# Four neighbouring tokens per partition in a pre-norm attention and mixture-of-experts kernel

## The chip, the cores and the metric

The kernel runs on one core of a Trainium2 chip. The metric is the device time of one execution in microseconds (us); the median of three runs of the kernel before is 660.56 us (660.55 to 660.78). A difference of 0.2% (1.3 us) is about what a measurement of this kernel can tell from none.

## What is computed

The input is `x`, 8 sequences of 512 tokens with 128 channels, all float32. A transformer layer is applied: causal attention with 16 heads of 8 channels, then a mixture of 8 experts with two experts chosen per token.

```python
x = x + attention(layernorm(x))          # qkv = x @ W_qkv.T + b; 16 heads, causal softmax; proj
xf = layernorm(x)                        # 4096 tokens
top_vals, top_idx = top_k(xf @ Wg, 2)
comb = one_hot(top_idx) * softmax(top_vals) * alpha
for e in range(8):
    a = gelu(layernorm(xf, ln_w[e], ln_b[e]) @ fc1_w[e] + fc1_b[e])    # 128 -> 512
    out += (a @ fc2_w[e] + fc2_b[e]) * comb[:, e]                      # 512 -> 128
x = x + out
```

## The kernel before

Five instruction streams (TensorE, ScalarE, VectorE, GpSimd and the sync engine SP, which issues nearly all DMAs) walk one common list of stages, written out by hand in tables (`FRONT`, `BACK`, `GROUP`, `ROUTE`, `LATE`): each engine runs its own part of every stage in that order and waits on semaphores. `B` = 8 sequences ("batches"), `T` = 512 tokens, `P` = 128 partitions, `NT` = T / P = 4 token tiles.

A batch is loaded by `load_x` (L424) into `xt`, with one token per partition and four tokens, 128 apart, in one partition: token 128 n + p lies in partition p, slot n. The layer norm makes `xn` in the same layout. TensorE transposes its four tiles into one PSUM bank, `misc`, and ScalarE copies the bank to `xnT`, channels on partitions and 512 tokens along the row (stage `xnT`, `turn_xn`, `copy_misc`, L712). From `xnT` TensorE makes q, k (L567) and v (L572). Attention runs in units of up to 512 score columns: a first pass for the row maxima (`pass1`, L587 and L591, reduced by VectorE at L842), a second pass for transposed scores (`pass2`, L608), exponentials on ScalarE (L741), the causal cut on GpSimd (L1113), and the product with v (L623). There are 44 units per batch; each engine's work for the neighbouring batches is placed between them.

The attention output comes back through DRAM as `onT`, channels by tokens. `project_out` (stage `proj`, L638) takes each 128 columns of `onT` as TensorE's weights and gives back 128 tokens by 128 channels in `misc`; VectorE adds it to `xt` (L866). All of these share the one bank `misc`: a stage may write it only when the stage before it in the list has been read. In the steady state the order on TensorE is: transposes of `xn` for batch b + 3, one unit, `proj` of batch b, one unit, q of batch b + 3. So `proj` waits until ScalarE has copied `xnT`.

Routing then ranks tokens per expert; `dispatch` (L1096) scatters each token's normed row, with its number and gate, to a place in `z_dram`. The token number is an integer taken from `token_ids` (L1074). 39 tiles of 256 rows are loaded (`z_in`) with the weights of their expert (`w_in`, 516 KB each, rows of 4128 bytes), pass through `fc1` and `fc2`, and are scattered by token number to `y_dram` (L1143), which holds the two results of a token next to each other, 1 KB per token.

At the end SP waits for the last scatter and issues eight loads of result pairs, `y_in` (L512, 512 KB each), and then eight stores of the output (L517, 256 KB each); `sum_y` on VectorE takes one batch after the other, adding the pair (L1010) and then `xt` (L1012). A store waits for its sum.

Of the kernel before, what the change touches and what calls it, by code (L numbers as in the profile page):

```python
# [10 lines left out]
ACT = mybir.ActivationFunctionType  # L11
AX = mybir.AxisListType

P = 128
# [45 lines left out]
def build(nc, x, wqT, wkT, wvT, bq, bk, bv, wpT, bp, wg, alpha, wpack, out):  # L60
    B, T, C = x.shape
# [4 lines left out]
    NT = T // P  # L66
# [12 lines left out]
    for b in range(1, B):  # L79
        n = NG * UNITS * (b - 1)  # L80
# [123 lines left out]
    with ExitStack() as ctx:  # L204
# [187 lines left out]
        def wait_filled(eng, stage):  # L392
            wait(eng, s_fill, misc_no[stage] + 1)
# [28 lines left out]
        def _(sp):  # L422
            def load_x(b):
                sp.dma_start(xt[:, NT * b:NT * b + NT, :],  # L424
                             x[b].rearrange("(n p) c -> p n c", p=P)).then_inc(s_x[b], 16)

            load_x(0)
            for i, w in enumerate((wqT, wkT, wvT)):
# [80 lines left out]
            def load_y(b):  # L509
                for i in range(TILES - Y_RING, TILES):  # L510
                    wait_added(sp, i)
                sp.dma_start(y_in[:, b, :, :], y_dram[2 * T * b:2 * T * b + 2 * T, :]  # L512
                             .rearrange("(n p j) c -> p n (j c)", p=P, j=2)).then_inc(s_yin[b], 16)

            def store_out(b):
                wait(sp, s_sum, b + 1)
                sp.dma_start(out[b].rearrange("(n p) c -> p n c", p=P), xt[:, NT * b:NT * b + NT, :])\  # L517
                  .then_inc(s_out, 16)

            def load_tile(i):  # L520
# [25 lines left out]
        def _(pe):  # L546
# [86 lines left out]
            def project_out(b):  # L633
                claim(("proj", b))
                wait(pe, s_on, b + 1)
                pe.wait_ge(s_wp, 32)
                for n in range(NT):
                    mm = pe.matmul(misc[:, n * P:n * P + P], onT[:, n * P:n * P + P], wp_s[:, :],  # L638
                                   start=True, stop=True)
                mm.then_inc(s_fill, 1)  # L640

# [66 lines left out]
        @block.scalar  # L708
        def _(act):
            def copy_misc(stage, dst):  # L710
                wait_filled(act, stage)
                act.activation(dst, misc[:, :], ACT.Copy).then_inc(s_free, 1)  # L712

            def turn_xn(b):
                copy_misc(("xnT", b), xnT[:, :])

            def biased(b, i, name):
                wait_filled(act, (name, b))
                if b > 0:
                    wait(act, s_split, split_no[("split", b - 1, i, 3)] + 1)  # L720
                act.activation(qk32[:, i, :], misc[:, :], ACT.Identity, bias=bqk_s[:, i:i + 1]).then_inc(s_free, 1)

            def split(b, i, step):

                if step == 0 and b > 0:
                    for half in range(2):
                        act.wait_ge(s_stack[i][(b - 1) % 2][half], 16 * PRODUCTS * ((b - 1) // 2 + 1))
                if step == 0:
                    wait(act, s_free, misc_no[(("q", b), ("k", b))[i]] + 1)
                if step % 2 == 0:  # L730
                    wait(act, s_split, split_no[("split", b, i, step)])
                    act.activation(parts[:, i, step // 2, :], qk32[:, i, :], ACT.Copy).then_inc(s_split, 1)  # L732

            def pass2(n):
                slot = slot_no[("pass2", n)] % SLOTS
                wait(act, s_pass2, n + 1)
                if n >= P_RING:
                    old_g, old_u = divmod(n - P_RING, UNITS)
                    row = NT - UNIT[old_u][0]
                    wait(act, s_pv, NT * old_g + PV_ORDER.index(row) + 1)  # L740
                act.activation(probs_of(n), columns(n, slot), ACT.Exp, scale=SCALE).then_inc(s_exp, 1)  # L741

            def pv_out(g):
                wait(act, s_pv, NT * (g + 1))
                wait(act, s_ostore[g % 2], 16 * (g // 2))
                act.activation(oT[:, g % 2, :], acc_bank[:, :], ACT.Copy).then_inc(s_pvout, 1)

            def copy_z(b):
                wait(act, s_z, b + 1)
                act.activation(z[:, b % 2, 1, :, 0:C], z[:, b % 2, 0, :, 0:C], ACT.Copy).then_inc(s_copy, 1)  # L750

            def turn_z(i):
                wait(act, s_tz, i + 1)
                act.wait_ge(s_win[i % W_RING], 16 * (i // W_RING + 1))
                wait(act, s_h, NK * (i - 1))
                act.activation(hdnT[:, i % 2, :], half(slots[:, NK, :], i), ACT.Identity, scale=aux(i, 0), bias=aux(i, 1))\  # L756
                   .then_inc(s_hdn, 1)

            def fc1(i):
                wait(act, s_y, i - 1)  # L760
                for k in range(NK):
                    wait(act, s_h, NK * i + k + 1)
                    act.activation(hidden[:, i % 2, k, :], half(slots[:, k, :], i), ACT.Gelu_apprx_tanh, bias=aux(i, 2 + k))\  # L763
                       .then_inc(s_gelu, 1)

            walk({"xnT": turn_xn, "q": lambda b: biased(b, 0, "q"), "k": lambda b: biased(b, 1, "k"),
                  "split": split, "pass2": pass2, "pv_out": pv_out,
                  "xfT": lambda b: copy_misc(("xfT", b), xfT[:, :]),
                  "r_copy": copy_z, "turn_z": turn_z, "fc1": fc1})
# [252 lines left out]
        def _(pool):  # L1022
            steps = [0]

            def link(ins):

                ins.then_inc(s_pool, 1)
                steps[0] += 1
                pool.wait_ge(s_pool, steps[0])
# [41 lines left out]
            def init_experts():  # L1071
                link(pool.iota(ids_i[:, :], pattern=[[0, 2 * NT], [1, E]], base=0, channel_multiplier=0))
                link(pool.tensor_copy(expert_ids[:, :, :].rearrange("p n e -> p (n e)"), ids_i[:, :]))
                link(pool.iota(token_ids[:, :, :], pattern=[[1, 2], [2 * P, B * NT]], base=0, channel_multiplier=2))  # L1074
                link(pool.iota(steps_i[:, :], pattern=[[TILE, CAP // TILE]], base=0, channel_multiplier=0))
                link(pool.tensor_copy(multiples[:, :], steps_i[:, :]))
                link(pool.iota(tiles_i[:, :], pattern=[[1, TILES]], base=0, channel_multiplier=0))
                link(pool.tensor_copy(tiles_f[:, :], tiles_i[:, :]))
                link(pool.iota(steps_i[:, 0:E], pattern=[[REGION, E]], base=0, channel_multiplier=0))
                link(pool.tensor_copy(region[:, :], steps_i[:, 0:E]))  # L1080
                link(pool.memset(upto[:, :, :], 1.0))
                pool.affine_select(out=upto[:, :, :], in_=upto[:, :, :], compare_op=ALU.is_ge, fill=0.0, base=0,
                                   pattern=[[1, E], [-1, E]], channel_multiplier=0).then_inc(s_ids, 1)
# [105 lines left out]
```

## Time and profile before

| | before |
|---|---|
| median of three runs | 660.56 us |
| the profiled execution, its time | 662.75 us |
| the profiled execution, its span | 660.9 us |
| TensorE busy | 79% of the span |
| VectorE / ScalarE / GpSimd busy | 59% / 49% / 57% |
| moved by DMA | 71.38 MB, 108 GB/s on average |

The span is the stretch that the trace covers; the time of an execution also has what lies around it, here 1.85 us. The kernel has four parts that can be told apart by their stretches of the span: a start with no overlap (0 to 29.6 us), attention (to some 440 us), the experts (to 638 us), and the final loads, sums and stores (to 660.9 us).

### The profile page before, as it was taken

Reading aid. Unit: us, or ns where it says so; the run is one execution under the profiler, and the core shown is the slowest. Engines: PE = TensorE matmul, PEld = TensorE weight load, DVE = VectorE, ACT = ScalarE, POOL = GpSimd, SP = SyncE. Lnnn points to the kernel's source line nnn. Section 1 sums busy time; section 2 is a strip of 40 time slices with the busy share of each in tenths; the row PEclk is TensorE's granted clock in tenths of the full one; section 3 lists DMA queues with packets and bytes.
Section 4 is the critical chain, followed back from the end, with each engine's and each line's share of the span. In section 5 each row is a group of like instructions: output and inputs, shape, how many; then the busy total and the mean of one; then the engine's idle time right before and its main releaser. Section 6 shows DMA issues by size and latency. Waiting matters only on the chain.

```text
span 660.9 us, 11909 instructions
## 1 busy us (share of the span) xinstructions
PE 521.8 (79%) x3532; PEld 313.2 (47%) x3564; DVE 387.0 (59%) x1141; ACT 323.6 (49%) x653; POOL 378.2 (57%) x724
## 2 busy tenths in 40 slices
PE   3366989978888878889888998658687799999940
PEld 1233434434434434434434443226475588888830
DVE  3384856869768878868868888741165122222216
ACT  2023665655565565565564666615142355555510
POOL 7452564475785785785785685921646454445530
PEclk9986989989889999989999999967777999999985
DMA  2546035143234234234235211216444566576529
GB/s 61 66 60 85 27 69 111 53 91 74 73 70 107 73 62 115 74 59 119 73 56 86 73 50 53 79 47 218 136 132 135 189 215 190 184 222 184 167 66 316
DMA packets 56021, 71.38 MB, mean 108 GB/s; under 512 B 11150, under 2 KB 42738, under 8 KB 55958
## 3 DMA queue, kind: packets, MB, share of 16 engines
q1 hardware_dynamic: 51414, 62.09, 36.4%
q0 software_dynamic: 4544, 8.54, 3.8%
q8 instruction: 29, 0.48, 0.3%
q14 instruction: 34, 0.28, 0.2%
HBM read 37.03 MB, written 21.40 MB: 88 GB/s over the span
## 4 chain that ended last, share of the span: by engine, by line
PE 40%; POOL 17%; DVE 16%; issue 9%; DMA 8%; SPq 5%; another core or an unknown queue 2%; ACT 2%; POOLq 0%; DVEq 0%; ACTq 0%
PE slots L682 9%; PE acc_bank L691 9%; DVE row_max L842 5%; PE acc_bank L623 5%; POOL probs L1113 5%; PE slots L608 4%; PE slots L591 4%; POOL z_dram L1096 4%; DMA stack_q<-max_rows 3%; POOL qk L1105 2%; PE slots L587 2%; SPq L451 2%; POOL rstd L1051 1%; DMA y_in<-y_dram 1%
## 5 line engine op out<-in xcount | busy, mean ns | idle before, releaser
L842 DVE TENSOR_REDUCE row_max<-slots 128x1 f32<-128x512 f32 (+3 forms) x352 | 210.3, 634 | 65.4 <-PE slots L591 63.0
L741 ACT ACTIVATE probs<-slots 128x512 f32<-128x512 f32 (+1 forms) x352 | 183.8, 561 | 115.1 <-PE slots L608 109.2
L1113 POOL TENSOR_SCALAR_AFFINE_SELECT probs<-probs 128x128 f32<-128x128 f32 (+2 forms) x352 | 119.8, 350 | 110.6 <-ACT probs L741 106.2
L608 PE MATMUL slots<-stack_q,stack_k 128*128 128x512 bf16 (+1 forms) x509 | 129.4, 311 | 29.7 <-ACT probs L741 15.3
L591 PE MATMUL slots<-stack_k,stack_q 125*128 125x256 bf16 (+3 forms) x512 | 133.1, 315 | 1.9 <-issue 0.4
L1143 POOL DMA_INDIRECT y_dram<-y,z_in x78 | 76.2, 977 | 93.6 <-DVE y L1004 77.1
L763 ACT ACTIVATE hidden<-slots,w_in 128x256 f32<-128x256 f32 x156 | 67.3, 473 | 85.7 <-PE slots L682 49.5
L623 PE MATMUL acc_bank<-probs,v 128*32 128x512 f32 (+3 forms) x1024 | 98.9, 461 | 1.7 <-POOL probs L1113 1.7
L587 PE MATMUL slots<-causal,ident_b 128*128 128x128 bf16 (+2 forms) x323 | 78.6, 243 | 21.6 <-DMA stack_k<-parts 11.1
L682 PE MATMUL slots<-hdnT,w_in 128*128 128x256 f32 x312 | 80.1, 403 | 6.5 <-ACT hdnT L756 2.7
L691 PE MATMUL acc_bank<-hidden,w_in 128*128 128x256 f32 x312 | 79.1, 395 | 5.0 <-issue 4.3
L587 PEld LDWEIGHTS slots<-causal,ident_b 128*128 128x128 bf16 x352 | 35.9, 102 | 98.8 <-DVE row_max L842 60.6
L1096 POOL DMA_INDIRECT z_dram<-z,pos x64 | 64.2, 1004 | 17.7 <-issue 17.7
L608 PEld LDWEIGHTS slots<-stack_q,stack_k 128*128 128x128 bf16 x512 | 48.3, 103 | 51.7 <-ACT probs L741 23.2
L682 PEld LDWEIGHTS slots<-hdnT,w_in 128*128 128x128 f32 x312 | 62.9, 204 | 17.6 <-DMA w_in<-in_wpack 4.6
L691 PEld LDWEIGHTS acc_bank<-hidden,w_in 128*128 128x128 f32 x312 | 57.9, 197 | 13.8 <-issue 6.3
L591 PEld LDWEIGHTS slots<-stack_k,stack_q 125*128 125x128 bf16 x512 | 49.3, 101 | 24.6 <-issue 9.3
L1004 DVE TENSOR_TENSOR y<-slots,z_in 128x256 f32<-128x256 f32 x39 | 16.5, 424 | 74.2 <-issue 39.8
L998 DVE TENSOR_SCALAR yT<-acc_bank,w_in 128x256 f32<-128x256 f32 x39 | 18.9, 484 | 59.3 <-PE acc_bank L691 44.4
L623 PEld LDWEIGHTS acc_bank<-probs,v 128*32 128x32 f32 x1024 | 21.0, 110 | 35.9 <-issue 20.1
L732 ACT ACTIVATE parts<-qk 128x512 bf16<-128x512 f32 x32 | 20.1, 629 | 31.8 <-POOL qk L1105 29.2
L1051 POOL TENSOR_TENSOR rstd<-var_eps,minus_half 128x4 f32<-128x4 f32 x24 | 24.9, 1040 | 17.0 <-DVE var_eps L797 16.1
(141 smaller groups left out, 506.6 us busy)
## 6 DMA issues: line engine op xcount, KB each, us to landing
w_in<-in_wpack SPq DMA_DIRECT2D x39, 516.0 KB
o_dram<-oT SPq DMA_DIRECT2D x32, 256.0 KB, 2.0
stack_q<-parts SPq DMA_DIRECT2D x96, 64.0 KB
stack_k<-parts SPq DMA_DIRECT2D x96, 64.0 KB
z_in<-z_dram SPq DMA_DIRECT2D x39, 132.0 KB
y_in<-y_dram SPq DMA_DIRECT2D x8, 512.0 KB, 7.6
xt<-in_x SPq DMA_DIRECT2D x8, 256.0 KB, 4.2
onT<-o_dram SPq DMA_DIRECT2D x8, 256.0 KB, 3.3
```

What stands on the lines that cost most here:

```text
L587: pe.matmul(cols[:, :, w - P:w], ident_b[:, :], causal[:, 0:len(heads), :], start=True, stop=False, skip_group_check=True)
L591: mm = pe.matmul(cols[:, i, :], q[0:K1, hh, blk * P:blk * P + P], k[0:K1, hh, 0:w], start=False, stop=True, skip_group_check=True)
L608: mm = pe.matmul(cols[:, i, :], k[0:K2, hh, blk * P:blk * P + P], q[0:K2, hh, blk * P:T], start=True, stop=True)
L623: mm = pe.matmul(acc_bank[32 * h:32 * h + 32, row * P:T], v1[:, b % 2, row, HPG * hg + h, :], p, start=(row == 0), stop=(row == PV_ORDER[- ...
L682: pe.matmul(half(slots[:, k, :], i), weights(i)[:, k * P:k * P + P], hdnT[:, i % 2, :], start=True, stop=True)\
L691: mm = pe.matmul(half(acc_bank[:, :], i), weights(i)[:, F + k * C:F + k * C + C], hidden[:, i % 2, k, :], start=k == 0, stop=k == NK - 1)
L741: act.activation(probs_of(n), columns(n, slot), ACT.Exp, scale=SCALE).then_inc(s_exp, 1)
L763: act.activation(hidden[:, i % 2, k, :], half(slots[:, k, :], i), ACT.Gelu_apprx_tanh, bias=aux(i, 2 + k))\
L842: dve.tensor_reduce(row_max[:, g % 2, heads[0]:heads[-1] + 1, w // P - 1], columns(n, slot), AX.X, ALU.max)\
L1096: pool.indirect_dma_start(out=z_dram[:, :], out_offset=bass.IndirectOffsetOnAxis(ap=pos[:, b % 2, i:i + 1], axis=0), in_=z[:, b % 2, j, n, ...
L1113: pool.affine_select(out=diag, in_=diag, compare_op=ALU.is_ge, fill=0.0, base=0, pattern=[[0, len(heads)], [1, P]], channel_multiplier=-1) ...
L1143: pool.indirect_dma_start(out=y_dram[:, :], out_offset=bass.IndirectOffsetOnAxis(ap=z_in[:, i % Z_RING, n, ID:ID + 1].bitcast(U32), axis=0 ...
```

## The change

Outside attention, partition p now holds tokens 4 p to 4 p + 3 instead of tokens p, 128 + p, 256 + p and 384 + p. The parts of the code that see the layout follow:

- `load_x` and `store_out` move 2 KB per partition in one piece, where it was four pieces of 512 bytes; the load of result pairs moves 4 KB per partition in one piece, where it was four of 1 KB.
- The transposed `xn` has its tokens in the new order, but attention needs them in sequence. ScalarE's copy of `misc` to `xnT` therefore reads 128 columns in a row and writes them 4 elements (16 bytes) apart.
- `project_out` must give back tokens in the new order, so its weights are every fourth column of `onT`, 16 bytes apart, in place of 128 neighbouring ones.
- `token_ids` counts in the new order.

Every engine issues the same instructions in the same order as before, with the same waits; only the access patterns of these six differ.

```diff
-                             x[b].rearrange("(n p) c -> p n c", p=P)).then_inc(s_x[b], 16)
+                             x[b].rearrange("(p n) c -> p n c", p=P)).then_inc(s_x[b], 16)
...
                 sp.dma_start(y_in[:, b, :, :], y_dram[2 * T * b:2 * T * b + 2 * T, :]
-                             .rearrange("(n p j) c -> p n (j c)", p=P, j=2)).then_inc(s_yin[b], 16)
+                             .rearrange("(p n j) c -> p n (j c)", p=P, j=2)).then_inc(s_yin[b], 16)
...
-                sp.dma_start(out[b].rearrange("(n p) c -> p n c", p=P), xt[:, NT * b:NT * b + NT, :])\
+                sp.dma_start(out[b].rearrange("(p n) c -> p n c", p=P), xt[:, NT * b:NT * b + NT, :])\
...
-                    mm = pe.matmul(misc[:, n * P:n * P + P], onT[:, n * P:n * P + P], wp_s[:, :],
+                    mm = pe.matmul(misc[:, n * P:n * P + P], onT[:, n:T:NT], wp_s[:, :],
...
             def turn_xn(b):
-                copy_misc(("xnT", b), xnT[:, :])
+
+                wait_filled(act, ("xnT", b))
+                act.activation(xnT[:, :].rearrange("c (p n) -> c n p", n=NT), misc[:, :].rearrange("c (n p) -> c n p", n=NT),
+                               ACT.Copy).then_inc(s_free, 1)
...
-                link(pool.iota(token_ids[:, :, :], pattern=[[1, 2], [2 * P, B * NT]], base=0, channel_multiplier=2))
+                link(pool.iota(token_ids[:, :, :], pattern=[[1, 2], [2 * T, B], [2, NT]], base=0, channel_multiplier=2 * NT))
```

## Rows read from the trace of the kernel before

**Rows 1.** The page's first part: busy us, share of span, instructions of each engine.

```profile
PE 521.8 (79%) x3532; PEld 313.2 (47%) x3564; DVE 387.0 (59%) x1141; ACT 323.6 (49%) x653; POOL 378.2 (57%) x724
```

**Rows 2.** Stretches of the span: length, busy us per engine, TensorE clock, DMA share, GB/s.

```profile
227.00:277.00 50.00, 42.04 (x345) 20.20 (x350) 39.94 (x125) 29.08 (x57) 35.92 (x78) 1.00 0.35 84
...
638.00:660.90 22.90, 0.00 (x0) 0.00 (x0) 11.04 (x16) 0.00 (x0) 0.72 (x1) 0.51 0.86 275
```

**Rows 3.** Chain that ended last, first 30 us: start us, length us, what.

```profile
1.73 3.47 DVE stack_q L783
...
10.10 0.61 ACT xnT L712
...
22.00 7.46 DMA stack_k<-parts
```

**Rows 4.** The same chain, third batch of attention.

```profile
125.80 0.60 ACT xnT L712
...
126.45 1.16 PE misc L638 x8
```

**Rows 5.** Timeline, 222 to 236 us: start, length, engine, instruction, idle time before.

```profile
226.99 0.66 PE L554 MATMUL misc<-ident,xn 128*128 128x128 f32 x4 [1.58 <-DVE max_rows L850]
...
227.69 0.60 ACT L712 ACTIVATE xnT<-misc 128x512 f32<-128x512 f32 x1 [2.11 <-PE misc L554]
...
228.34 1.16 PE L638 MATMUL misc<-wp_s,onT 128*128 128x128 f32 x8 [0.19 <-ACT xnT L712]
...
230.19 0.60 ACT L741 ACTIVATE probs<-slots 128x512 f32<-128x512 f32 x1 [1.03 <-PE slots L608]
...
230.85 0.41 POOL L1113 TENSOR_SCALAR_AFFINE_SELECT probs<-probs 128x256 f32<-128x256 f32 x1 [1.69 <-ACT probs L741]
```

**Rows 6.** Waits, 25 to 440 us: who for whom, us in total, times, longest.

```profile
PE misc L638 <- ACT xnT L712: 1.0, 5, 0.2
```

**Rows 7.** Timeline of the end.

```profile
639.92 7.19 SPq L512 DMA_DIRECT2D y_in<-y_dram  x8
643.72 0.69 DVE L1010 TENSOR_TENSOR pair<-y_in 128x512 f32<-128x512 f32 x1 [8.01 <-DMA y_in<-y_dram]
...
647.17 9.45 SPq L517 DMA_DIRECT2D out<-xt  x8
...
655.31 0.69 DVE L1012 TENSOR_TENSOR xt<-pair,xt 128x512 f32<-128x512 f32 x1
```

**Rows 8.** Stretches of 1 us, columns as in rows 2 (last: GB/s).

```profile
641.00:642.00 1.00, 0.00 (x0) 0.00 (x0) 0.00 (x0) 0.00 (x0) 0.00 (x0) 0.50 0.75 250
643.00:644.00 1.00, 0.00 (x0) 0.00 (x0) 0.28 (x1) 0.00 (x0) 0.00 (x0) 0.50 1.08 383
...
658.00:659.00 1.00, 0.00 (x0) 0.00 (x0) 0.00 (x0) 0.00 (x0) 0.00 (x0) 0.50 1.15 344
...
618.00:619.00 1.00, 1.00 (x7) 0.87 (x6) 0.09 (x1) 0.00 (x0) 0.62 (x1) 1.00 1.00 405
```

**Rows 9.** DMA issues: what, count, KB each, median us from issue to landing.

```profile
o_dram<-oT SPq DMA_DIRECT2D x32, 256.0 KB, 2.0
...
out<-xt SPq DMA_DIRECT2D x8, 256.0 KB, 4.9
```

**Rows 10.** GpSimd fills by form: count, busy us, mean ns of one, idle before.

```profile
L1068 POOL MEMSET v<- 128x128 f32 x1 | 0.3, 313 | 0.1
...
L1033 POOL MEMSET ident<- 128x128 f32 x1 | 0.2, 204 | 0.1
...
L1087 POOL MEMSET z<- 128x32 f32 x1 | 0.1, 126 | 0.1
```

**Rows 11.** ScalarE by form, columns as in rows 10.

```profile
L741 ACT ACTIVATE probs<-slots 128x384 f32<-128x384 f32 x128 | 60.5, 491 | 51.8 <-PE slots L608 50.3 <-PE acc_bank L623 0.7 <-issue 0.5
...
L712 ACT ACTIVATE xnT<-misc 128x512 f32<-128x512 f32 x8 | 4.8, 597 | 35.8 <-PE misc L554 35.8
```

**Rows 12.** Weight loads of L638: ns shortest/median/longest, first and last start us.

```profile
L638 PEld LDWEIGHTS misc<-wp_s,onT x64: 186/192/338, 126.5 to 466.2; 128*128 128x128 f32 x64
```

## The prediction, made before the changed kernel ran

> **What bounds the kernel now.** I read the page's busy times first: TensorE leads with 79% of the span and no engine is full [rows 1], so stages have to be looked at singly. The stretches show two that matter here. In a steady stretch of attention, 50 us per batch, TensorE is busy 42 us, VectorE 40, GpSimd 36, and the DMA engines 35% [rows 2]: four engines pass work round, and DMA is not short. At the end, 22.9 us, TensorE does nothing and DMA moves 22.9 us x 275 GB/s = 6.3 MB [rows 2], which is the eight loads and eight stores (8 x 768 KB). So larger pieces can only pay at the end.
>
> Next the chain that ended last. At the start it runs through a fill on VectorE that ends at 5.20 us, not through the load of `x`; then through ScalarE's copy to `xnT`, and later through a DMA between two SBUF tensors that the change leaves alone [rows 3]. In the third batch it runs through the copy to `xnT` and right on through `proj` [rows 4]. The timeline of a later batch shows why: TensorE waits 1.58 us for VectorE, transposes `xn`, waits again for ScalarE's copy, and does `proj` in 1.16 us; only then come the scores for which ScalarE waited 1.03 us, and the exponential for which GpSimd waited 1.69 us [rows 5]. During this passage everybody stands still for whoever is in it. TensorE waits for that copy before `proj` in five of the batches [rows 6]. So the two compute instructions that the change touches lie on the path in those five, and the copy also in the first batch.
>
> **The end, part by part.** SP issues the first load at 639.92 us, data flow from about 641, VectorE starts at 643.72, and its last sum ends at 655.31 + 0.69 = 656.0; the span ends 4.9 us later [rows 7]. SP needs 7.19 us to issue eight loads and only then begins with the stores [rows 7], whose data queue behind the loads. DMA runs at 344 GB/s when only 512-byte stores are left, and at 250 to 383 GB/s with 1 KB loads [rows 8]. What do pieces of 4 KB reach? The expert weights move in rows of 4128 bytes, and a stretch with them shows 405 GB/s [rows 8]. I take that for the loads: 4.19 MB / 405 = 10.4 us. For 2 KB stores no stretch stands alone; the bounds are 344 (no gain: 6.1 us) and 405 (5.2 us), and I take the upper, since 2 KB is four times the present piece. All data at 344 take 6.29 MB / 344 = 18.3 us; after the change 15.5 us (16.4 with slow stores). Gain 2.8 us (1.9).
>
> VectorE could be late instead. It needs 11.04 us for its 16 sums [rows 2]. If the first pair lands 0.4 us earlier (512 KB at 405 instead of some 300 GB/s), at 643.3, the last sum ends by 654.7 with small gaps. A store of 256 KB in rows of 2 KB into an idle queue lands 2.0 us after issue (`o_dram`), against 4.9 us for the output now [rows 9]: 656.7, and half a microsecond to the end: 657.2. That would be a gain of 3.7 us, so the data set the end, not VectorE, by about 1 us. I take 2.8 us, with ends 1.9 and 3.7.
>
> **Loads of x.** The first lands while VectorE still fills a tensor [rows 3]; the other seven are started more than a batch ahead of their use, and a shorter transfer on engines that are 35% busy frees nobody. If the cover of the fill were gone, the first would be worth a few tenths of a microsecond. Taken as zero. The order of `token_ids` changes values only: the same instructions, the same count of rows per expert, rows of the same size to other places. Zero, with nothing in the trace that sets another price.
>
> **The copy to xnT.** It takes 597 ns now, and 128 columns more or less cost about (597 - 491) / 128 = 0.83 ns each [rows 11]. No row shows ScalarE writing single elements apart. Lower bound: nothing. The nearest row is on GpSimd: a fill of 128 elements, each 128 bytes from the next, takes 313 ns where 128 neighbouring elements take 204, so 0.85 ns more per element, double the price; 32 elements in separated pairs take 126 ns, with no such addition (from those to the 128 neighbours it is 78 ns over 96 elements, 0.81 ns each) [rows 10]. At that price the copy takes 512 x 0.85 = 0.44 us more, 1.03 us. I take it: it is the only write of lone elements that the trace has. Exposed: once at the start [rows 3], five times ahead of `proj` [rows 6], and about 0.3 us for the two batches that have no `proj` behind the copy: 6 x 0.44 + 0.3 = 2.9 us. Bounds 0 and 2.9.
>
> The Trainium skill ("Advanced Engine Details and Errata", SBUF Cachelines) speaks against this change: lines are 16 bytes, and at least two hits on a line are needed to hide the access, else there is a penalty. Lone elements slower and pairs not [rows 10] agree with it; by the rule the copy and the weight load both pay, and a sum with both is the first rival's.
>
> **The weight loads of proj.** Each takes 192 ns [rows 12], 8 per batch, 145 ns from one to the next (1.16 us / 8) [rows 5]. The trace has no TensorE read of columns apart. Lower bound: nothing, if the float32 load is paced by the array. Upper: 128 x 0.85 = 109 ns more per load, 0.87 us per batch if all of it shows. I take nothing, since the only dear row is a write on another engine; this is the weakest choice.
>
> **Sum.** -2.8 + 2.9 + 0 = +0.1: the profiled execution (span 660.9, time 662.75 us) would stay at 662.85; on the median, 660.7 us. If the stall moves as described, what is late next is still the same passage, 0.44 us later.
>
> **Rivals.**
> *The weights pay as well: slower.* If TensorE's reads cost what GpSimd's lone writes do, a load takes 301 ns and the spacing grows in proportion, 145 to 227 ns: 0.66 us per batch, in the five batches whose passage everybody waits for [rows 5, 6]: 3.3 us, 664.0 us. All eight batches unhidden would be 8 x 0.87 = 7 us, 667.7. For it: both are reached through the same memory. Against: a different port, and a read. It decides from 35 ns per load on.
>
> *Nothing pays: faster.* If lone writes at a step of 16 bytes cost ScalarE nothing, only the end is left: 660.56 - 2.8 = 657.8 us (656.9 to 658.7). For it: the dear fill [rows 10] is on another engine and steps 128 bytes, not 16.
>
> *The end doesn't move.* If 344 GB/s [rows 8] is a limit of the memory whatever the piece, the change keeps its costs alone: 660.56 + 2.9 = 663.5 us. For it: the rate is the same to 1% through the stores' last microseconds. Against: 383 and 405 GB/s elsewhere [rows 8].
>
> **How the numbers follow.** Forecast (copy doubled, weights free, end 2.8 us shorter), 660.7 us: 0.34, with an own range of 659.5 to 661.6. Nothing pays, 657.8: 0.31. Weights pay too, 664.0: 0.28. End unmoved, 663.5: 0.07. Something within 0.2% (1.3 us, about what a measurement can tell from no change, so 659.3 to 661.9) is nearly all of the forecast, 0.29 after what leaks to either side. Faster: 0.31 and a little of the forecast, 0.35. Slower: 0.28 + 0.07 and a little, 0.36. Signs are mixed, so the range reaches to both rivals: from 657.0 (a few hundredths of the case without prices lie below) to 665.0 (the dearer third of the weights' case lies above).
>
> **What would show it.** The group of the `xnT` copy: near 1.03 us, or 0.60. The group of `proj`'s weight loads: 192 ns, or 300; and the length of eight of its matmuls, 1.16 us or 1.8. TensorE's wait for the copy ahead of `proj`: 0.19 us each, or 0.6. At the end, the stretches of 1 us near 400 GB/s in place of 344, and SP done with eight load issues after some 4 us rather than 7.19. I am wrong if the copy stays at 0.60 us, if the weight loads grow by over 35 ns, if stores of 2 KB run no faster, or if a delay of 0.4 us in the passage is made up again before the next batch, in which case the costs vanish although the instructions got slower.

## The result and the profile after

The changed kernel takes 668.53 us at the median of ten runs (663.51 to 677.92), the kernel before 660.56 us (657.28 to 663.95). The ratio is 1.012, with a 95% interval of 1.0081 to 1.0159: **slower by 1.2%**, some 8 us. The forecast was 660.7 us, and its range ended at 665.0. One of the ten, 677.92 us, was a slow execution and is left out of the ratio. The profiled execution after took 666.1 us, less than most of the ten; its span is 664.3 us (660.9 before).

The busy times hardly moved (against [rows 1], where TensorE had 521.8 us and ScalarE 323.6): 

```profile
PE 521.9 (79%) x3532; PEld 317.6 (48%) x3564; DVE 386.2 (58%) x1141; ACT 326.3 (49%) x653; POOL 379.5 (57%) x724
```

Only the weight loads (+4.4 us) and ScalarE (+2.7 us) show something. The groups by shape say where; columns are shortest/median/longest duration in ns, then first and last start:

```profile
L638 PEld LDWEIGHTS misc<-wp_s,onT x64: 307/330/332, 127.4 to 473.1; 128*128 128x128 f32 x64
L638 PE MATMUL misc<-wp_s,onT x64: 331/397/603, 127.4 to 473.2; 128*128 128x128 f32 x64
...
L717 ACT ACTIVATE xnT<-misc x8: 1068/1080/1084, 10.1 to 331.9; 128x512 f32<-128x512 f32 x8
```

The copy to `xnT` grew from 597 to 1080 ns [rows 11], a weight load of `proj` from 192 to 330 ns [rows 12]. The timeline of the passage that [rows 5] shows of before (start, length, engine, instruction, idle time ahead of it):

```profile
228.78 0.66 PE L554 MATMUL misc<-ident,xn 128*128 128x128 f32 x4 [1.61 <-DVE max_rows L853]
...
229.47 1.08 ACT L717 ACTIVATE xnT<-misc 128x512 f32<-128x512 f32 x1 [2.14 <-PE misc L554]
...
230.60 2.13 PE L638 MATMUL misc<-wp_s,onT 128*128 128x128 f32 x8 [0.68 <-ACT xnT L717]
...
233.44 0.60 ACT L744 ACTIVATE probs<-slots 128x512 f32<-128x512 f32 x1 [2.09 <-PE slots L608]
...
234.10 0.41 POOL L1116 TENSOR_SCALAR_AFFINE_SELECT probs<-probs 128x256 f32<-128x256 f32 x1 [2.87 <-ACT probs L744]
```

Eight matmuls of `proj` take 2.13 us where they took 1.16, and TensorE waits 0.68 us for the copy where it waited 0.19. Behind them ScalarE waits 2.09 us (1.03 before) and GpSimd 2.87 (1.69): of the 1.45 us that the two add here, 1.06 and 1.18 us show in the waits. But there is a third row, which the prediction had not looked at. Waits, before and then after (who for whom, us in total, times, longest):

```profile
PE slots L608 <- DMA stack_q<-max_rows: 14.3, 5, 9.4
```

```profile
PE slots L608 <- DMA stack_q<-max_rows: 21.5, 11, 9.4
...
DVE xt L869 <- PE misc L638: 14.9, 7, 2.6
...
PE misc L638 <- ACT xnT L717: 2.9, 5, 0.7
```

TensorE's scores wait 7.2 us more for a small transfer, `max_rows`, that the change doesn't touch.

The end, with what [rows 7] showed of before:

```profile
643.99 4.26 SPq L512 DMA_DIRECT2D y_in<-y_dram  x8
647.48 0.69 DVE L1013 TENSOR_TENSOR pair<-y_in 128x512 f32<-128x512 f32 x1 [7.72 <-DMA y_in<-y_dram]
...
648.93 11.65 SPq L517 DMA_DIRECT2D out<-xt  x8
...
651.73 0.69 DVE L1013 TENSOR_TENSOR pair<-y_in 128x512 f32<-128x512 f32 x1 [1.50 <-DMA y_in<-y_dram]
...
657.47 0.69 DVE L1013 TENSOR_TENSOR pair<-y_in 128x512 f32<-128x512 f32 x1 [0.34 <-DMA y_in<-y_dram]
...
659.53 0.69 DVE L1015 TENSOR_TENSOR xt<-pair,xt 128x512 f32<-128x512 f32 x1
```

SP issues the loads in 4.26 us (7.19 before). VectorE's last sum (L1015) ends at 660.22, 4.1 us ahead of the span's end. Stretches of 1 us (last column GB/s), against [rows 8]:

```profile
646.00:647.00 1.00, 0.00 (x0) 0.00 (x0) 0.00 (x0) 0.00 (x0) 0.00 (x0) 0.50 0.92 344
...
655.00:656.00 1.00, 0.00 (x0) 0.00 (x0) 0.97 (x3) 0.00 (x0) 0.00 (x0) 0.50 1.00 352
657.00:658.00 1.00, 0.00 (x0) 0.00 (x0) 0.66 (x2) 0.00 (x0) 0.00 (x0) 0.50 1.03 397
658.00:659.00 1.00, 0.00 (x0) 0.00 (x0) 0.97 (x3) 0.00 (x0) 0.00 (x0) 0.50 1.07 412
```

The 2 KB stores run at some 400 GB/s; in the full stretches from 646 to 657 us, with loads in them, the rate goes from 242 to 426. From the first load's issue to the span's end this execution needs 20.31 us, before 20.98.

So the pair of profiles divides like this: TensorE's last scores (L608) end 7.3 us later (441.56 for 434.30), the stretch from there to the first load of y is 3.2 us shorter (202.4 for 205.6), and the end is 0.7 us shorter. The middle stretch takes anything from 200.2 to 205.6 us in the eighteen profiles of this case, whatever parts they have, so its 3.2 us say nothing of the change; the loss arises in attention.

### The profile page after: what moved, and what is told of

Same layout as the page of the kernel before. It is cut to its first block, busy times and chain, and to the rows that moved or that the text cites. A ratio compares the mean times of both kernels' runs of the same rounds, so it can differ in the third digit from the quotient of the medians.

```text
span 664.3 us, 11909 instructions
## 1 busy us (share of the span) xinstructions
PE 521.9 (79%) x3532; PEld 317.6 (48%) x3564; DVE 386.2 (58%) x1141; ACT 326.3 (49%) x653; POOL 379.5 (57%) x724
## 4 chain that ended last, share of the span: by engine, by line
PE 44%; POOL 15%; DVE 14%; DMA 10%; issue 9%; SPq 3%; ACT 3%; another core or an unknown queue 3%; POOLq 0%; ACTq 0%; DVEq 0%
PE acc_bank L691 10%; PE slots L682 10%; DMA stack_q<-max_rows 5%; PE acc_bank L623 5%; PE slots L608 5%; PE slots L591 4%; DVE row_max L845 4%; POOL probs L1116 4%; POOL z_dram L1099 3%; POOL qk L1108 2%; SPq L451 2%; PE slots L587 2%; PE misc L554 2%; DMA y_in<-y_dram 2%
## 5 line engine op out<-in xcount | busy, mean ns | idle before, releaser
L608 PE MATMUL slots<-stack_q,stack_k 128*128 128x512 bf16 (+1 forms) x509 | 128.0, 307 | 36.9 <-DMA stack_q<-max_rows 21.5
L591 PE MATMUL slots<-stack_k,stack_q 125*128 125x256 bf16 (+3 forms) x512 | 131.0, 310 | 1.8 <-issue 0.2
L623 PE MATMUL acc_bank<-probs,v 128*32 128x512 f32 (+3 forms) x1024 | 96.1, 448 | 0.9 <-POOL probs L1116 0.9
L587 PE MATMUL slots<-causal,ident_b 128*128 128x128 bf16 (+2 forms) x323 | 78.2, 242 | 18.7 <-DMA stack_k<-parts 11.1
L608 PEld LDWEIGHTS slots<-stack_q,stack_k 128*128 128x128 bf16 x512 | 47.1, 100 | 59.5 <-issue 28.3
L1001 DVE TENSOR_SCALAR yT<-acc_bank,w_in 128x256 f32<-128x256 f32 x39 | 18.9, 484 | 59.2 <-PE acc_bank L691 45.5
```

Source lines behind the costliest of these rows:

```text
L587: pe.matmul(cols[:, :, w - P:w], ident_b[:, :], causal[:, 0:len(heads), :], start=True, stop=False, skip_group_check=True)
L591: mm = pe.matmul(cols[:, i, :], q[0:K1, hh, blk * P:blk * P + P], k[0:K1, hh, 0:w], start=False, stop=True, skip_group_check=True)
L608: mm = pe.matmul(cols[:, i, :], k[0:K2, hh, blk * P:blk * P + P], q[0:K2, hh, blk * P:T], start=True, stop=True)
L623: mm = pe.matmul(acc_bank[32 * h:32 * h + 32, row * P:T], v1[:, b % 2, row, HPG * hg + h, :], p, start=(row == 0), stop=(row == PV_ORDER[- ...
```

## The experiments

Ratios are to runs of the kernel before on the same chip. Their intervals are ±0.3 to 0.7%, coarser than the 0.2% taken ahead of the result, so single pairs tell little apart; what counts is several runs with the same part, and the rows. plain_weights, plain_copy, plain_both, stores_large and x_large leave out the matching half of a reordering, so that their output pairs tokens wrongly. In plain_weights, plain_copy and x_large that happens ahead of the routing, and the experts get other rows; the stretch from the last scores to the first load of y, 200.9 to 202.8 us in these three, lies within the spread of the rest.

### The four parts

**The row order and the large loads of y alone**, on the kernel before:

```diff
-                             .rearrange("(n p j) c -> p n (j c)", p=P, j=2)).then_inc(s_yin[b], 16)
+                             .rearrange("(p n j) c -> p n (j c)", p=P, j=2)).then_inc(s_yin[b], 16)
-                link(pool.iota(token_ids[:, :, :], pattern=[[1, 2], [2 * P, B * NT]], base=0, channel_multiplier=2))
+                link(pool.iota(token_ids[:, :, :], pattern=[[1, 2], [2 * T, B], [2, NT]], base=0, channel_multiplier=2 * NT))
```

> The kernel before with one part of the change alone: the rows of y_dram are numbered so that a partition's four tokens (128 apart, as before) lie together, so only the result loads move in pieces of 4 KB; x and output keep pieces of 512 bytes, copy and weights read and write neighbours. Theory S (the two strided accesses cost the time): the copy stays at 597 ns, the weight loads at 192 ns, SP issues the first result load at 639.9 us as before, and the end is 0.5 to 2 us shorter: 658.5 to 660 us against 660.6 for before. Rival C (strides are covered; the time was lost to the token order, which changes where the rows of z_dram and y_dram lie and with it the expert stage): this kernel shares the new row order of y_dram, so it comes out 3 us or more slower than before.

Measured: 0.9995 (0.9962 to 1.0027). New token numbers and rows show no cost; a slower expert stage falls as a cause.

**The changed kernel without the stride in the weights**, then **with old `x` and a plain copy**:

```diff
-                    mm = pe.matmul(misc[:, n * P:n * P + P], onT[:, n:T:NT], wp_s[:, :],
+                    mm = pe.matmul(misc[:, n * P:n * P + P], onT[:, n * P:n * P + P], wp_s[:, :],
```

> The changed kernel with the weights of proj read as 128 neighbouring columns again, which gives proj's rows to other tokens. Theory S: loads fall from 330 to 192 ns, eight matmuls of proj from 2.13 to 1.16 us, that is 0.97 us per batch; five to seven of the eight batches show it, so 4.9 to 6.8 us less than the changed kernel. Rival C: the loads fall as well, but the time stays within 2 us of the changed kernel.

```diff
-                             x[b].rearrange("(p n) c -> p n c", p=P)).then_inc(s_x[b], 16)
+                             x[b].rearrange("(n p) c -> p n c", p=P)).then_inc(s_x[b], 16)
-                act.activation(xnT[:, :].rearrange("c (p n) -> c n p", n=NT), misc[:, :].rearrange("c (n p) -> c n p", n=NT),
+                act.activation(xnT[:, :], misc[:, :],
```

> The changed kernel with x loaded in the old layout (512-byte pieces) and the copy to xnT written to neighbours; the weights of proj stay apart and results and output stay in large pieces, so tokens are paired wrongly. Theory S: the copy falls from 1080 to 597 ns, TensorE's wait for it ahead of proj from 0.68 to 0.19 us; 0.48 us in five batches and at the start, and some in the second and third: about 3 us less than the changed kernel. Rival C: within 1 us of the changed kernel.

Measured: plain_weights 1.0052 (1.0014 to 1.009), loads at 192 ns; plain_copy 1.0059 (1.0027 to 1.009), copy at 597 ns. Either takes back about half of the loss, plain_copy with two parts at once, the copy and x.

**The larger pieces at the end alone**, which is the edit of y_rows and that of the stores (shown next) on the kernel before:

> Both of the above at once: the kernel before with large pieces for results and output only, tokens paired wrongly at the end. Theory S: attention as before (first result load issued at about 640 us), the end 0.7 to 2 us shorter, so 658.5 to 660 us, 8 to 10 us less than the changed kernel. Rival C: 3 us or more above before.

**The stores alone**:

```diff
-                sp.dma_start(out[b].rearrange("(n p) c -> p n c", p=P), xt[:, NT * b:NT * b + NT, :])\
+                sp.dma_start(out[b].rearrange("(p n) c -> p n c", p=P), xt[:, NT * b:NT * b + NT, :])\
```

> The kernel before with only the stores of the output in 2 KB pieces, while the loads of y stay at 1 KB; the output pairs tokens wrongly. y_rows (large loads, 512-byte stores) had 0.9995 and plain_both (both large) 0.9947. Theory T (the stores' rate sets the end): ratio 0.994 to 0.997, some 1.3 to 3 us less from the first load's issue to the span's end. Rival U (only both together help, because the loads must be issued early for the stores to start early): ratio 0.998 to 1.000.

Measured: plain_both 0.9947 (0.9916 to 0.9978), stores_large 0.9991 (0.9953 to 1.003). With y_rows at 0.9995, only both together show a gain. From the first load's issue to the span's end: 20.98, 22.62 and 21.60 us in the three profiles with small pieces at the end, 20.45 with large loads, 21.45 with large stores, and 19.66 at the mean of the thirteen profiles with both (19.06 to 20.39). That is 2.1 us less than 21.73, the mean of the first three. It is still a small difference for one profile: in the pair before and after it was 0.7.

### Which access pays

Four versions of the changed kernel put the strides elsewhere; all compute the same output. **The copy reads apart instead of writing apart** (read_apart):

```diff
-                act.activation(xnT[:, :].rearrange("c (p n) -> c n p", n=NT), misc[:, :].rearrange("c (n p) -> c n p", n=NT),
+                act.activation(xnT[:, :].rearrange("c (p n) -> c p n", n=NT), misc[:, :].rearrange("c (n p) -> c p n", n=NT),
```

> The changed kernel, but ScalarE's copy now reads its PSUM operand 16 bytes apart and writes xnT in neighbours; the output is the same. Theory W (it is the write of lone elements to SBUF that is dear): the copy is back near 0.60 us, TensorE's wait for it ahead of proj near 0.2 us each, and the kernel some 4 us faster than the changed one, a ratio to before near 1.006, as plain_copy had. Rival A (any access at a step of 16 bytes pays, read or write, SBUF or PSUM): the copy stays near 1.08 us and the ratio near 1.012.

**VectorE reads apart, so that the weights are neighbours** (dve_order; `proj` then reads `onT2`):

```diff
-                dve.tensor_tensor(onT[:, :], onT[:, :], o_inv[:, :], ALU.mult).then_inc(s_on, 1)
+                dve.tensor_tensor(onT2[:, :].rearrange("c (n p) -> c n p", n=NT), onT[:, :].rearrange("c (p n) -> c n p", n=NT),
+                                  o_inv[:, :].rearrange("c (p n) -> c n p", n=NT), ALU.mult).then_inc(s_on, 1)
```

> The changed kernel, but VectorE's multiplication by o_inv reads both operands 16 bytes apart and writes neighbours to a second tile, so that proj's weights are neighbours; the output is the same. Theory W (TensorE's weight load and ScalarE's write are dear, VectorE's read is not): loads 192 ns, proj eight in 1.16 us, the multiplication near 0.73 us as before, ratio near 1.005, as plain_weights had. Rival A (every engine pays for a step of 16 bytes): loads 192 ns as well, but the multiplication near 1.2 to 1.5 us; the path gets back 0.97 us per batch at proj and gives up to 0.7 us per batch at the multiplication, if that isn't covered by the copy to xnT ahead of proj: ratio 1.005 to 1.011.

**TensorE's transposes write apart in PSUM** (and the copy is plain), alone (turn_apart) and then with VectorE's edit (moved_both):

```diff
-                transpose_tiles(("xnT", b), xn)
+                for n in range(NT):
+                    mm = pe.transpose(misc[:, n:T:NT], xn[:, n, :], ident[:, :])
+                mm.then_inc(s_fill, 1)
```

> The changed kernel, but TensorE's transposes of xn write their results 16 bytes apart in PSUM, so that ScalarE's copy to xnT is neighbours on both sides; the output is the same. Theory W (a PSUM write of TensorE is paced by the array): the transposes' matmuls stay at 282 ns and the copy at 0.60 us, ratio near 1.006. Rival A (PSUM pays for the step too): the matmuls of the transposes grow by 109 ns or more each, four per batch one after the other, so 0.44 us per batch come back in another place and the ratio stays near 1.011.

> The changed kernel with both accesses moved: TensorE's transposes write 16 bytes apart in PSUM, VectorE's multiplication by o_inv reads 16 bytes apart; ScalarE's copy and proj's weight loads are neighbours; the output is the same. Theory W: all of the strides' price is gone and what the larger pieces give is left, a ratio near 0.995 to before, as plain_both had. Rival A: the prices are only moved, ratio 1.000 to 1.010. A third possibility, that plain_both's gain came from something else than the pieces: ratio 0.999 to 1.001 with the copy at 0.60 us and the loads at 192 ns.

Measured, by shape, columns as above: read_apart's copy, turn_apart's transposes, dve_order's multiplication.

```profile
L717 ACT ACTIVATE xnT<-misc x8: 597/597/597, 10.1 to 335.2; 128x512 f32<-128x512 f32 x8
```

```profile
L563 PE MATMUL misc<-ident,xn x32: 272/273/446, 9.0 to 331.2; 128*128 128x128 f32 x32
```

```profile
L864 DVE TENSOR_TENSOR onT<-onT,o_inv x8: 1082/1136/1153, 125.1 to 470.6; 128x512 f32<-128x512 f32 x8
```

ScalarE reads PSUM at a step of 16 bytes for nothing (597 ns in the kernel before as well), TensorE writes PSUM so for nothing (273 ns there as well), and VectorE pays for two SBUF reads of that step: 1136 ns for 733. So theory W was right of ScalarE and wrong of VectorE. The Trainium skill ("Advanced Engine Details and Errata", PSUM Cachelines) says that any access pattern in PSUM that isn't contiguous slows matmuls down significantly; these float32 transposes don't agree with it (272/273 ns either way), and the measurement decides here. The Trainium skill's rule for SBUF, cited in the prediction, agrees with all three dear accesses: ScalarE's write (597 to 1080 ns), TensorE's weight load (192 to 330), VectorE's read (733 to 1136).

The times: read_apart 1.0104 (1.006 to 1.0149), turn_apart 1.007 (1.0024 to 1.0117), dve_order 1.0101 (1.0053 to 1.0148), moved_both 1.0082 (1.0033 to 1.0132). read_apart got its copy back but not the time, 1.0104 where 1.006 had been expected; its interval just reaches that. moved_both was the surprise: both strides gone from the copy and the weights, the larger pieces kept, and still 0.8% slower, where plain_both had been 0.5% faster. VectorE's 0.4 us per batch, 3.2 us if all of it shows, doesn't make up these 1.3%, some 9 us.

### The third cost: the load of x

plain_both and moved_both differ by x in 2 KB pieces and by VectorE's dearer multiplication; this section follows the first, and read_both below divides the two. Around 298 to 309 us SP starts the same issues in both, shifted by 0.83 us and alike to 0.02 us. plain_both, timeline:

```profile
298.98 0.42 SPq L424 DMA_DIRECT2D xt<-in_x  x1
299.51 4.05 SPq L451 DMA_DIRECT2D stack_q<-parts  x6
303.67 4.38 SPq L451 DMA_DIRECT2D stack_k<-parts  x6
308.09 0.97 SPq L466 DMA_DIRECT2D stack_q<-max_rows  x1
...
312.09 0.38 PE L608 MATMUL slots<-stack_q,stack_k 128*128 128x512 bf16 x1
```

moved_both:

```profile
298.15 0.42 SPq L425 DMA_DIRECT2D xt<-in_x  x1
298.68 4.04 SPq L452 DMA_DIRECT2D stack_q<-parts  x6
302.83 4.38 SPq L452 DMA_DIRECT2D stack_k<-parts  x6
307.25 0.76 SPq L467 DMA_DIRECT2D stack_q<-max_rows  x1
...
313.92 0.38 PE L611 MATMUL slots<-stack_q,stack_k 128*128 128x512 bf16 x1 [3.04 <-DMA stack_q<-max_rows]
```

In both, `max_rows` is issued 9.1 us after `x`. In plain_both TensorE takes the rows 4.0 us after that without a wait; in moved_both they are there after 6.67 us, and TensorE has waited 3.04. What lies between are twelve transfers of 64 KB to `stack_q` and `stack_k`. The trace has their 768 packets of 1 KB, and from the first to the last of them took:

```
what stands ahead of the twelve, by kernel            mean of batches 4, 5 and 6, us
x in 512-byte pieces, one transfer (5 kernels)        8.6 to  9.2  (before 8.9, plain_both 9.1)
x in 2 KB pieces, or in two transfers (10 kernels)    9.9 to 10.7  (after 10.1, moved_both 10.7)
no load of x (3 kernels)                             11.0 to 11.2
the last batch, which has no load of x ahead         10.2 to 11.5
```

Single batches spread more: 8.2 to 10.0 us behind small pieces, 8.9 to 11.5 behind 2 KB, 10.6 to 11.5 with none.

Theory Q blames the larger pieces. **x in 2 KB pieces alone**, with the transposes written apart, on the kernel before:

```diff
-                             x[b].rearrange("(n p) c -> p n c", p=P)).then_inc(s_x[b], 16)
+                             x[b].rearrange("(p n) c -> p n c", p=P)).then_inc(s_x[b], 16)
```

> The kernel before with the load of x in 2 KB pieces (four neighbouring tokens in a partition) and TensorE's transposes of xn written 16 bytes apart in PSUM, which puts the tokens of attention back in order; proj, the residual, the loads and stores at the end are as before, so that the output pairs tokens wrongly. Theory Q (the 512-byte pieces of x kept the sixteen DMA engines in step for the twelve 64 KB transfers to stack_q and stack_k that follow in the queue; with 2 KB pieces these take longer, max_rows, which queues behind them, lands later and TensorE waits for it): the twelve transfers of batches 4 to 6 take 9.5 to 11.5 us instead of 8.3 to 9.5, TensorE's wait for max_rows in the scores grows from 14 to about 18 us, ratio to before 1.004 to 1.008. Rival N (the size of x's pieces does nothing, and the waits differ by chance): wait near 14 us, ratio 0.999 to 1.001.

Measured: 1.0063 (1.0022 to 1.0105), the wait for `max_rows` 18.9 us, the twelve in 9.9, 9.4 and 11.5 us. That is what theory Q forecast; its reason, 512-byte pieces that keep the engines in step, did not outlast the next runs. Nor is it shown that the time is lost by way of this wait. TensorE's last scores end at 434.1 to 434.5 us in the four profiles with old x and no stride (before, y_rows, plain_both, stores_large), with 12.8 to 14.3 us of waiting for `max_rows`. x_large has 18.9 us of it and ends them at 435.2; two kernels described below have 23.0 us and 434.9 (rb_x32), 16.0 us and 437.6 (read_both).

**Smaller pieces again, in two transfers**, on moved_both and on the changed kernel:

```diff
-                sp.dma_start(xt[:, NT * b:NT * b + NT, :],
-                             x[b].rearrange("(p n) c -> p n c", p=P)).then_inc(s_x[b], 16)
+                for j in range(2):
+                    sp.dma_start(xt[:, NT * b + j:NT * b + NT:2, :],
+                                 x[b].rearrange("(p n) c -> p n c", p=P)[:, j:NT:2, :]).then_inc(s_x[b], 16)
```

> moved_both, but x is loaded in 512-byte pieces by two transfers (tokens 0 and 2 of each partition, then 1 and 3); the layout and the output are the same. Theory Q: TensorE's wait for max_rows in the scores falls from 17.7 to about 14 us, and the ratio to before from 1.008 to 0.995 to 1.000. Rival N (what is left in moved_both is VectorE's multiplication, 1.13 us for 0.73, or the transposes): ratio stays at 1.005 to 1.010, the wait near 18 us.

> The changed kernel, but x is loaded in 512-byte pieces by two transfers; the layout and the output are the same. Theory Q: wait for max_rows from 21.5 to about 15 us, ratio from 1.012 to 1.006 to 1.009, with the copy at 1.08 us and the weight loads at 330 ns. Rival N: ratio stays at 1.012.

Measured: 1.0213 (1.0155 to 1.0272) and 1.0229 (1.0163 to 1.0295). Both missed, and by much. The twelve stayed at 10.4 and 10.3 us, and `max_rows` is issued 0.8 us later, since SP has a second issue ahead of them. That doesn't explain 1% more, which stays open. The thought that 512 bytes by themselves keep the engines in step finds no support here: the pieces were small and the twelve slow.

**Both strides on ScalarE's reads of PSUM**, with x left in 2 KB pieces (to read_apart, the copies to `oT` are added):

```diff
-                act.activation(oT[:, g % 2, :], acc_bank[:, :], ACT.Copy).then_inc(s_pvout, 1)
+                act.activation(oT[:, g % 2, :].rearrange("c (n p) -> c n p", n=NT), acc_bank[:, :].rearrange("c (p n) -> c n p", n=NT),
+                               ACT.Copy).then_inc(s_pvout, 1)
-                    mm = pe.matmul(misc[:, n * P:n * P + P], onT[:, n:T:NT], wp_s[:, :],
+                    mm = pe.matmul(misc[:, n * P:n * P + P], onT[:, n * P:n * P + P], wp_s[:, :],
```

> The changed kernel with both strides put on ScalarE's reads of PSUM, which read_apart showed to be free: the copy to xnT reads 16 bytes apart, and the copies of the attention result to oT read 16 bytes apart, so that onT arrives in the new order and proj's weights are neighbours; the output is the same. Copy 0.60 us, copies to oT 0.60 us, loads 192 ns, VectorE's multiplication 0.73 us. Theory Q (x in 2 KB pieces costs what x_large lost, 0.6%, and the large pieces at the end give back 0.5%): ratio 0.999 to 1.003, TensorE's wait for max_rows near 18 us. Rival N (x costs nothing, moved_both was slow by VectorE's multiplication): ratio near 0.995, wait near 14 us.

Measured: 0.9985 (0.995 to 1.002), just under theory Q's range and with rival N's 0.995 at the end of the interval; the wait for `max_rows` is 16.0 us, between the two forecasts. In its groups by shape nothing is dear any more (the copies to `oT` took 592 ns before as well; the 338 ns stand in the kernel before too [rows 12]):

```profile
L749 ACT ACTIVATE oT<-acc_bank x32: 592/592/623, 73.6 to 441.6; 128x512 f32<-128x512 f32 x32
...
L638 PEld LDWEIGHTS misc<-wp_s,onT x64: 186/192/338, 129.2 to 465.4; 128*128 128x128 f32 x64
```

That is the new layout at the price of the old one, 1.3% better than the changed kernel, and still no gain over before: by the fit below, what the end gives, x takes.

It also divides the surprise of moved_both. The two kernels differ by VectorE's multiplication (and by which free access to PSUM carries the other stride), and lie 0.97% apart, some 6.4 us, with 4 us of uncertainty. read_both and plain_both differ by x and lie 0.38% apart, 2.5 us, with 3. So the larger part of moved_both's loss goes with VectorE's dear reads, more than the 3.2 us of their durations. Part of it may be `proj` itself: in moved_both's profile it takes 1.93 to 2.08 us in four batches, with a granted clock of 0.50 to 0.55, although its weights are neighbours; in plain_both it does so less (1.63 to 1.90 us in three), 1.8 us less over the eight batches.

**The place of that load**: read_both with x behind `max_rows` in SP's queue, or eleven stack transfers earlier (rb_x8, 8 in place of 32 in the line below); then the kernel before with its load in small pieces behind `max_rows`.

```diff
-        at(NG * UNITS * (b - 2) + 20, "load_x", b)
+        at(NG * UNITS * (b - 2) + 32, "load_x", b)
```

> read_both with the load of x moved behind max_rows in SP's queue, so that the twelve 64 KB transfers have no load of x ahead of them; the output is the same. Theory Q1 (2 KB pieces ahead of them disturb the transfers): they take 8.3 to 9.5 us in batches 4 to 6, the wait for max_rows falls to 14 us, ratio 0.994 to 0.998. Theory Q2 (512-byte pieces ahead of them helped, and 2 KB pieces are like none): they take 10.5 to 11.5 us as they do in the last batch, which has no load of x ahead of it, the wait stays at 18 us or more, ratio as read_both or above.

> read_both with the load of x moved eleven stack transfers and one of max_rows earlier in SP's queue, to where more than 40 us are left before its use; the output is the same. Theory Q1: the twelve transfers in 8.3 to 9.5 us, wait for max_rows 14 us, ratio 0.994 to 0.998. Theory Q2: 10.5 to 11.5 us, wait 18 us or more, ratio as read_both or above.

> The kernel before with its load of x (512-byte pieces) moved behind max_rows in SP's queue; the output is the same. Theory Q1: nothing changes, ratio 0.997 to 1.002, wait for max_rows near 14 us. Theory Q2: the twelve transfers take 10.5 to 11.5 us instead of 8.4 to 9.5, the wait for max_rows grows to 18 us or more, ratio 1.004 to 1.010.

Measured: 1.0013 (0.9973 to 1.0054), 0.9997 (0.9957 to 1.0037) and 1.0038 (1.0003 to 1.0074). The twelve took 11.0, 11.2 and 11.1 us, longer than with a load of x just ahead of them. So Q2 holds where it speaks of the transfers: a load of x in 512-byte pieces ahead of them *shortens* them by some 2 us, and one in 2 KB pieces does less of that. Part of this is a later start: the first of the twelve's packets comes 1.4 to 2.6 us after the first issue behind one load of x, 1.3 us without. From the first issue to the last packet's start it is 10.9 us at the mean behind 512-byte pieces, 12.5 behind 2 KB and 12.4 with none, so that by their landing 2 KB pieces are like none, as Q2 says. For TensorE's wait it was right once in three: 23.0 us, but 16.4 and 14.9 in the other two. Moving the load is no cure. Why a transfer ahead of others makes them faster was not found.

## Why the prediction was wrong

Eight of the runs carry the four parts in known combinations: the changed kernel has all; plain_weights lacks the weights' stride; plain_copy lacks the copy's stride and the new x; plain_both has the end alone; read_apart and turn_apart lack the copy's stride; x_large has x alone; read_both has x and the end. Fitted by least squares to their eight ratios, each weighted by its interval (from which the ± come too), and turned into time with 660 us:

```
part                     fitted            predicted
copy to xnT apart        +2.9 us (±2.3)    +2.9
weights of proj apart    +6.4 us (±1.8)     0
x in 2 KB pieces         +3.0 us (±1.7)     0
the end                  -3.3 us (±1.6)    -2.8
sum, before rounding     +8.9 us           +0.1  (measured +8.0, 1.2%)
```

With dve_order and moved_both added, and a fifth part for VectorE's dear reads, the four move by 0.3 us at most, and the fifth comes to +5.0 us (±2.7). The other runs have half of the end, x in two transfers or x in another place, and are left out.

**Right: what bounds the kernel.** The passage of transposes, copy and `proj` is where the others stand still, and most of what was added in it showed in the waits behind it (1.06 us more for ScalarE, 1.18 for GpSimd in the passage above).

**Right: the copy.** 1.03 us predicted from GpSimd's fill, 1.08 measured; TensorE's wait ahead of `proj` went from 0.19 to 0.68 us, foretold as 0.6. The price came from another engine at a step of 128 bytes, so that it fitted this closely was partly luck, and its worth in time, 2.9 us, is known only to ±2.3.

**Wrong: "I take nothing" for the weight loads**, the step the prediction itself called its weakest choice. They are reads of SBUF, as dear as writes: 192 to 330 ns, 138 ns more, above even the upper end (109 ns). The spacing grew by more than the rival's proportion (330/192 of 145 would be 249): 145 to 267 ns, 0.97 us per batch instead of 0.66. The eight matmuls take longer in the three batches without a copy ahead as well (1.05 to about 2.0 us at 384, 424 and 472 us), so it is not five batches alone that lengthened. But two batches of the kernel before were already long, with a lower granted clock (the column behind the two busy times; TensorE's and its loads' busy time of L638, before, then plain_copy):

```profile
228.30:229.50 1.20, 1.16 (x8) 0.97 (x8) 1.00 0.21 67
327.90:330.00 2.10, 2.07 (x8) 1.77 (x8) 0.50 0.33 121
```

```profile
230.50:232.80 2.30, 2.23 (x8) 1.93 (x8) 0.53 0.39 145
```

Weights apart take 2.13 us at a granted clock of 1.00 and 2.23 to 2.24 at 0.52 to 0.54 (plain_copy, read_apart), where neighbouring ones take 1.16 and 1.96 to 2.05 (x_at_32, rb_x8): the step costs 0.97 us at the full clock and 0.2 to 0.3 at about half of it. Over its eight batches `proj` takes 10.35 us before and 16.62 after, 6.3 us more, next to the fitted 6.4. The ends of attention say the same. The last scores end at 434.1 to 434.5 us with old x and no stride, 435.7 with new x and the copy apart (plain_weights), 440.3 with the weights apart and old x (plain_copy), and 437.7 to 443.5 with the weights apart and new x (turn_apart, after, read_apart).

**Wrong: "Loads of x. Taken as zero."** The argument was that nobody waits for x, which is started "more than a batch ahead". The lead is shorter, 22 us in the last batch (issued at 297.1 us, first read by VectorE at 319.2), but with some 4 us to landing nobody does wait. That is beside the point: other transfers stand behind x in the same queue, and TensorE waits for the last of them, 14.3 us in the kernel before, a row that was not read. What the runs show in place of the zero is 3.0 us (±1.7); that it is lost in this wait is not shown, and the cause stays open.

**Right in size, wrong in its limit: the end.** The range of 1.9 to 3.7 us holds the 2.1 us of the profiles' means and the 3.3 us of the fit, though the one pair shows 0.7. But the prediction let the data set the end, not VectorE. After the change VectorE's sums stand back to back from 651.73 to 660.22 us but for 0.34 us, so the larger pieces ran into VectorE; the best profiles (19.06 and 19.12 us) are the 11.4 and 11.1 us from its first sum to the end of its last, of which it is busy for 11.04, with 3.6 and 3.9 us ahead and 4.1 behind. Stretches with loads of 4 KB also reached the 405 GB/s taken only now and then (242 to 426); the stores reached it.

**Right: `token_ids`** (y_rows), the same instructions at the same price. The rival "weights pay too" had the mechanism, but at 664.0 us half its price and no x. Its outer figure, 667.7 us with all eight batches unhidden, comes near the 668.5 partly by luck, as x is missing in it and the price per load is too small. Slower was given 0.36.

## What to carry to other kernels

Where a layout has to change, put the stride where it is free: here on ScalarE's read of PSUM or TensorE's write to PSUM, not on ScalarE's write, VectorE's read or TensorE's weight load in SBUF. A single float32 per 16 bytes of SBUF made these three instructions 1.8, 1.55 and 1.7 times as long. And before a transfer is costed at nothing because its own reader has time, look at what stands behind it in its queue, and at who waits for that.

## What had not been expected of the hardware

- A float32 weight load, 128 columns at a step of 16 bytes, takes 330 ns instead of 192, and the matmuls follow each other at 267 ns instead of 145. At a granted clock of about 0.53 the step costs less: eight matmuls take 2.23 to 2.24 us with it and 1.96 to 2.05 without, for 2.13 and 1.16 at 1.00.
- ScalarE reading PSUM at that step: 597 ns, as without; TensorE writing it: 273 ns, as without.
- Twelve SBUF-to-SBUF transfers of 64 KB took 8.6 to 9.2 us with 512 rows of 512 bytes ahead of them in the queue, 9.9 to 10.7 with 128 rows of 2 KB (8 kernels) or the small rows in two transfers (2 kernels), and 11.0 to 11.2 with no load of x just ahead.
